# Message layer of a graph network: own-row products placed ahead of the loop, four late sums on chip, turnings in float32r

### What is the reference?

```python
edge_feat = jnp.concatenate([x[src], x[dst], edge_attr], axis=-1)
h = mish(edge_feat @ W1 + b1)
messages = mish(h @ W2 + b2)
agg = jax.ops.segment_sum(messages, dst, num_segments=x.shape[0])
u = mish(jnp.concatenate([x, agg], axis=-1) @ W3 + b3)
out = u @ W4 + b4
y = x + out                       # then a layer norm over the row
```

### Which lines change?

Own-row products are made before the loop (five) and in its first steps (three), and kept with their bias in a new buffer. The last four groups' sums stay on chip. The gathered rows, the identity and the loaded sums are float32r, in the loop and in the node update. The turning of the loaded sums and the addition of three late sums stand between the loop's last steps. After the loop only the half of W3 for the sums is multiplied; VectorE adds the own part, where ScalarE added the bias. The row additions of b4 and beta move between the steps of mish, and the product with W4 takes tiles 0 to 2 first, then 3, then 4.

```diff
-    LATE = 3
+    LATE = 4
+    OWN = [(m, f) for m in range(KF) for f in range(2)]
-        early, late = sb("early", [P, RING + 2, PT * D]), sb("late", [P, 6, PT * D])
+        gathered, ident_r = sb("gathered", [P, RING, PT * D], F32R), sb("ident_r", [P, P], F32R)
+        early, late = sb("early", [P, KF * WIDE]), sb("late", [P, 6, PT * D])
+        own_part = sb("own_part", [P, KF, NP])
...
+                pe.wait_ge(loaded["w3"], 16)
+                for m, f in OWN[0:5]:
+                    own_rows(m, f)
...
+                def begin(a):
+
+                    if a == 2:
+                        own_rows(*OWN[5])
+                        own_rows(*OWN[6])
+                    if a == 3:
+                        own_rows(*OWN[7])
+                        tab.need(pe, ("own",) + OWN[6])
...
-                                mm = pe.matmul(z1[:, c, j * P:(j + 1) * P], from_rows[ring][:, j, c * P:(c + 1) * P],
-                                               k.ident[:, :], is_transpose=True, start=(c % 2 == 0 and j == 0), stop=False)
+                                mm = pe.matmul(z1[:, c, j * P:(j + 1) * P].bitcast(F32R), from_rows[ring][:, j, c * P:(c + 1) * P],
+                                               ident_r[:, :], is_transpose=True, start=(c % 2 == 0 and j == 0), stop=False)
...
                 def between(a, n):
                     if a == 2:
                         pe.wait_ge(S["h1_ready"], n * PAIRS + (PAIRS - 1))
-                        own_rows(0, 0)
-                        own_rows(0, 1)
+                        for i in range(2):
+                            turn_sums(i)
                     if a == 3:
-                        own_rows(1, 0)
-                    if a == 4:
-                        own_rows(1, 1)
+                        pe.wait_ge(S["z2_ready"], n * PAIRS + (PAIRS - 1))
+                        for i in range(2, NT):
+                            turn_sums(i)
...
-                for m in range(2, KF):
-                    for f in range(2):
-                        own_rows(m, f)
-                        summed_rows(m, f)
+                for m, f in OWN:
+                    bank = node.open(pe, ("u", m, f))
+                    node.made(chain(pe, bank[:, 0:HALF], [(w3[1][:, c, m * P:(m + 1) * P], aggT[:, c, f * HALF:(f + 1) * HALF])
+                                                          for c in range(KF)]))
+                for tiles in (range(3), range(3, 4), range(4, NT)):
+                    for c in range(KF):
+                        pe.wait_ge(S["u_ready"], c + 1)
+                        for i in tiles:
...
+                    if a == 5:
+                        own.wait()
+                        node.need(dve, ("aggT", 2))
+                        node.need(dve, ("aggT", NT - 1))
+                        for w in range(LATE - 1):
+                            add_late(w, n)
...
+                        node.took(("u", m, f), dve.tensor_tensor(z[:, m, half], bank[:, 0:HALF], own_part[:, m, half], ALU.add))
```

More of the change, by code:

```diff
@@ L1419, in edge_layer @@
         index = [sb(f"index{a}", [P, 2, 2, PT], I32) for a in range(2)]
-        early, late = sb("early", [P, RING + 2, PT * D]), sb("late", [P, 6, PT * D])
-        from_rows = [early[:, a, :].rearrange("p (j d) -> p j d", j=PT) for a in range(RING)]
-        m1 = [early[:, RING + a, :] for a in range(2)]
+        gathered, ident_r = sb("gathered", [P, RING, PT * D], F32R), sb("ident_r", [P, P], F32R)
+        early, late = sb("early", [P, KF * WIDE]), sb("late", [P, 6, PT * D])
+        from_rows = [gathered[:, a, :].rearrange("p (j d) -> p j d", j=PT) for a in range(RING)]
+        m1 = [early[:, a * PT * D:(a + 1) * PT * D] for a in range(2)]
         z2, m2, h2 = ([late[:, 2 * n + a, :] for a in range(2)] for n in range(3))
@@ L1426, in edge_layer @@
         sum_rows = [sb(f"sum_rows{a}", [P, D // 2]) for a in range(2)]
-        late_sums = sb("late_sums", [P, LATE, KF, WIN])
+        own_part = sb("own_part", [P, KF, NP])
+        zero = own_part[:, 0, 0:D]
+        late_more = sb("late_more", [P, (LATE - 2) * KF * WIN])
+        late_sums = [cols(t[:, a * KF * WIN:(a + 1) * KF * WIN], WIN) for t in (w1_raw, late_more) for a in range(2)]
         b3 = sb("b3", [P, KF])
@@ L1431, in edge_layer @@
         st, mv, rstd = sb("st", [P, NT, 6]), sb("mv", [P, NT, 2]), sb("rstd", [P, NT])
-        late_flat, early_flat = late[:, :, :].rearrange("p a b -> p (a b)"), early[:, :, :].rearrange("p a b -> p (a b)")
+        late_flat = late[:, :, :].rearrange("p a b -> p (a b)")
         tables = {"src": cols(late_flat[:, 0:NT * D], D), "dst": cols(late_flat[:, NT * D:2 * NT * D], D)}
         rows = {n: ws[:, i, :] for i, n in enumerate(("b4", "gamma", "beta"))}
-        w3, w4 = (wd[:, :, :], rows_of(k.logc, KF)), rows_of(k.C, KF)
+        w3, w4 = (rows_of(k.logc, KF), rows_of(k.logc, KF)), rows_of(k.C, KF)
         z, uT = cols(late_flat[:, 0:KF * NP], NP), cols(late_flat[:, KF * NP:2 * KF * NP], NP)
-        agg, e = cols(early_flat[:, 0:NT * D], D), cols(early_flat[:, 0:KF * NP], NP)
-        aggT = cols(early_flat[:, KF * NP:KF * NP + KF * WIDE], WIDE)
-        parts = [Mish(z[:, m, :], e[:, m, :], uT[:, m, :]) for m in range(KF)]
+        agg = cols(gathered[:, :, :].rearrange("p a b -> p (a b)")[:, 0:NT * D], D)
+        aggT = cols(early[:, :], WIDE)
+        parts = [Mish(z[:, m, :], uT[:, m, :], uT[:, m, :]) for m in range(KF)]
         ps_z1 = [pb(f"z1p{a}", [P, KF * EDGE]) for a in range(2)]
@@ L1451, in edge_layer @@
             "x_ready", "late_added", "last_loaded", "last_cleared", "last_ready")}
-        loaded = {n: sem("loaded_" + n) for n in ("ws", "wd", "b1", "w2", "rows_b3", "w3", "w3b_w4")}
+        loaded = {n: sem("loaded_" + n) for n in ("ws", "wd", "b1", "w2", "rows", "b3", "w3", "w3b_w4")}
         zero_stored, src_stored, dst_stored, sum_stored, out_stored = (
@@ L1472, in edge_layer, with run_steps @@
                 tab.add((name, i), "vec")
+        for m, f in OWN:
+            tab.add(("own", m, f), "sca")
         node = Plan(sem("node_ready"), {"vec": sem("node_taken_vec"), "sca": sem("node_taken_sca")},
-                    {"A": bank_A, "B": bank_B, "C": bank_C})
+                    {"AB": bank_A + bank_B, "C": bank_C})
         for i in range(NT):
-            node.add(("aggT", i), "vec", "B")
-        for m in range(2):
-            for f in range(2):
[L1479 to L1485, removed]
+            node.add(("aggT", i), "vec" if i < 3 else "sca", "AB")
+        for m, f in OWN:
+            node.add(("u", m, f), "vec", "AB" if m < KF - 1 else "C")
+        for i in range(NT):
+            node.add(("w4", i), "vec", "AB")
         def sweeps(eng):
             return eng.value_load(k.sweeps[0:1, 0:1], min_val=0, max_val=MAXSWEEPS - 1)
-        def run_steps(eng, step, between=None):
+        def run_steps(eng, step, between=None, begin=None):
             n = sweeps(eng)
             for a in range(DEPTH):
+                if begin is not None:
+                    begin(a)
                 step(lambda add: a + add, lambda lag: (a - lag) // 2, a % 4, lambda lag: lag <= a, False)
@@ L1518, in _ @@
                 sp.dma_start(b2[:, :], k.dram["b2"][None, :].to_broadcast([P, D])).then_inc(S["loaded_once"], 16)
+                halves = k.dram["w3"].rearrange("(c p) n -> p c n", p=P)
+                sp.dma_start(w3[0], halves[:, 0:KF, :]).then_inc(loaded["w3"], 16)
+                sp.dma_start(b3[:, :], k.dram["b3_cols"]).then_inc(loaded["b3"], 16)
                 rows_used = LAST_EDGES // TPG
@@ L1527, in _ @@
                 for i in range(NT):
-                    sp.dma_start(k.agg[i * P:(i + 1) * P, :], zero[:, :]).then_inc(zero_stored, 16)
-                sp.dma_start(k.agg[NP:NP + WIN, :], zero[0:WIN, :]).then_inc(zero_stored, 16)
+                    sp.dma_start(k.agg[i * P:(i + 1) * P, :], zero).then_inc(zero_stored, 16)
+                sp.dma_start(k.agg[NP:NP + WIN, :], zero[0:WIN]).then_inc(zero_stored, 16)
                 for name, table, stored in (("src", k.src_table, src_stored), ("dst", k.dst_table, dst_stored)):
@@ L1552, in _ @@
                 n = run_steps(sp, step)
-                halves = k.dram["w3"].rearrange("(c p) n -> p c n", p=P)
-                sp.dma_start(w3[0], halves[:, 0:KF, :]).then_inc(loaded["w3"], 16)
                 for name in ("b4", "gamma", "beta"):
-                    sp.dma_start(rows[name], k.dram[name][None, :].to_broadcast([P, D])).then_inc(loaded["rows_b3"], 16)
-                sp.dma_start(b3[:, :], k.dram["b3_cols"]).then_inc(loaded["rows_b3"], 16)
+                    sp.dma_start(rows[name], k.dram[name][None, :].to_broadcast([P, D])).then_inc(loaded["rows"], 16)
+                tab.need(sp, ("own",) + OWN[-1])
                 sp.dma_start(w3[1], halves[:, KF:2 * KF, :]).then_inc(loaded["w3b_w4"], 16)
@@ L1565, in _ @@
                 for i in range(NT):
```

(115 more changed lines are left out.)

5 lines of the change are left out of this document (2 added, 3 removed).

### Where does the old version spend its time?

One profiled execution on the slowest core, in us unless ns is written; L12 is line 12 of the kernel. 1 busy time (PEld: TensorE's weight loads), 2 busy tenths in 40 slices (PEclk: granted clock), 3 DMA queues, 4 the chain that ended last, 5 costly groups with the idle time before them and its releaser, 6 DMA issues. The chain is left out here.

```text
span 1711.8 us, 25079 instructions
## 1 busy us (share of the span) xinstructions
PE 1584.9 (93%) x8514; PEld 1233.4 (72%) x8514; DVE 1197.6 (70%) x1915; ACT 1085.5 (63%) x1492; POOL 674.9 (39%) x496
## 2 busy tenths in 40 slices
PE   4889599999999999999987899999999999999986
PEld 4755396888688778967743777777777777777863
DVE  8987546565555656465532689888888888888854
ACT  8841426544554546355510799999999999999831
POOL 3420200120012001200304778788878888888100
PEclk9999699999999999999998999999999999999988
DMA  3001420022012201211035777777677777777310
GB/s 102 0 0 39 129 82 25 7 68 87 26 31 81 74 1 32 81 31 64 0 116 164 160 147 139 151 138 151 134 154 140 149 140 148 144 145 172 84 34 31
DMA packets 108086, 154.08 MB, mean 90 GB/s; under 512 B 42954, under 2 KB 48074, under 8 KB 107506
## 3 DMA queue, kind: packets, MB, share of 16 engines
q0 software_dynamic: 73872, 87.97, 26.3%
q1 hardware_dynamic: 34146, 65.21, 12.2%
HBM read 141.02 MB, written 11.86 MB: 89 GB/s over the span
## 5 line engine op out<-in xcount | busy, mean ns | idle before, releaser
L1622 POOL DMA_INDIRECT edge_early<-dst_table,edge_index x158 | 307.0, 1943 | 56.9 <-issue 54.8
L222 PE MATMUL edge_z2p<-edge_w_hi,edge_h_hi 128*128 128x512 f32 x628 | 257.0, 409 | 0.1
L222 PE MATMUL edge_z2p<-edge_w_hi,edge_h_lo 128*128 128x512 f32 x628 | 249.1, 397 | 0.0
L222 PE MATMUL edge_z2p<-edge_w_lo,edge_h_hi 128*128 128x512 f32 x628 | 249.1, 397 | 0.0
L1591 POOL DMA_INDIRECT edge_early<-src_table,edge_index x158 | 170.8, 1081 | 96.4 <-issue 35.9
L880 POOL TENSOR_TENSOR tr_r<-tr_r,tr_row_b 128x512 f32<-128x512 f32 x40 | 59.2, 1512 | 277.3 <-ACT C L1115 277.1
L869 POOL TENSOR_TENSOR tr_cw<-tr_cw_raw,tr_cw 32x1024 fp32r<-32x1024 f32 x8 | 19.0, 2369 | 358.1 <-ACT tr_cw L1076 358.1
L222 PEld LDWEIGHTS edge_z2p<-edge_w_hi,edge_h_hi 128*128 128x128 f32 x628 | 118.4, 189 | 53.9 <-issue 28.7
L222 PEld LDWEIGHTS edge_z2p<-edge_w_hi,edge_h_lo 128*128 128x128 f32 x628 | 118.5, 189 | 28.7
L222 PEld LDWEIGHTS edge_z2p<-edge_w_lo,edge_h_hi 128*128 128x128 f32 x628 | 118.6, 189 | 24.8
L1901 DVE TENSOR_TENSOR edge_late<-edge_z2p,edge_b 128x1024 f32<-128x1024 f32 x79 | 96.7, 1224 | 45.5 <-PE edge_z2p L222 45.2
(11 more groups left out here) (327 smaller groups left out, 3995.8 us busy)
## 6 DMA issues: line engine op xcount, KB each, us to landing
edge_attr<-in_attr_T SPq DMA_DIRECT2D x78, 128.0 KB
tr_w_raw<-in_m SPq DMA_DIRECT2D x8, 1024.0 KB, 5.3
agg<-edge_sum_rows POOLq DMA_DIRECT2D x37, 128.0 KB
tr_w_raw<-in_wv SPq DMA_DIRECT2D x4, 1024.0 KB, 5.3
tr_w_raw<-in_wq SPq DMA_DIRECT2D x4, 1024.0 KB, 5.3
tr_w_raw<-in_wk SPq DMA_DIRECT2D x4, 1024.0 KB, 6.6
tr_w_raw<-in_wo SPq DMA_DIRECT2D x4, 1024.0 KB, 7.1
tr_cw_raw<-in_cond_w SPq DMA_DIRECT2D x4, 768.0 KB, 5.8
```

The costliest lines, as they stand in the source:

```text
L222: mm = pe.matmul(out, a, b, start=(n == 0), stop=(n == last))
L1622: pool.indirect_dma_start(out=from_rows[ring][:, j, :], out_offset=None, in_=k.dst_table, in_offset=bass.IndirectOffsetOnAxis(ap=index[rin ...
```

### How long did it take before?

| what | before |
|---|---|
| time, median of 3 (lowest, highest) | 1715.35 us (1714.13, 1715.79) |
| profiled execution: its own time / its span | 1713.49 us / 1711.8 us |
| busy TensorE / VectorE / ScalarE / GpSimd | 1584.9 / 1197.6 / 1085.5 / 674.9 us |
| mean granted TensorE clock | 0.978 |
| last layer: first instructions, first turning of the loop | 882.6 us, 938.36 us |
| last turning of the loop, last sum of messages taken | 1607 us, 1639.4 us |

### What was predicted before the run?

The prediction took TensorE as the bound in the message loop, with ScalarE close behind; 1715 - 16 (loop) - 11 (earlier products) - 14 (first product to first tile) + 1 (start) = 1675 us, range 1658 to 1692.

### What happened to the run time?

The edit saved 1.7% of the run time.

The changed kernel takes 1686.06 us (median of four runs, 1684.47 to 1687.19), beside 1715.52 us for the kernel before, a ratio of 0.983 (95% interval 0.9815 to 0.9841): 29.5 us or 1.7% faster.

What follows compares the result with a forecast made beforehand.

Steps and rivals of the forecast that it cites:

- the term of the loop: Message loop: float32r turnings save an estimated 0.2 us a pair, between nothing and 0.4, over about 76 pairs: 16 us gained.
- First product to first tile: Node update, first product to first tile of the last product taken: about 29 instead of 43 us, 14 us gained.
- What follows the first tile: From the first tile of the last product to the end of the span: 18 us, unchanged.
- Earlier start of the products: Behind the loop: node update products start near 1639.5 instead of 1650.47 us, 11 us gained.
- Start: Ahead of the loop: five own-row products fill TensorE's 12.18 us wait, three go into first steps; about 1 us net lost.
- The rival that was named: Message loop: float32r turnings take twice the pitch, 0.9 us more a pair, 67 us in all, about 1758 us; slower: chance 0.04.

### Why the direction and the range were right, and the term of the loop was not

**Main cause.** The kernel became 29.5 us faster mainly because the own-row products of the node update, 17.2 us of TensorE time that stood near and behind the end of the loop, moved to its start, where TensorE had waited 12.2 us for gathered rows. With all of them put back behind the loop, the stretch from the last turning to the end took 99.5 us instead of 83.1: 16.4 of the 22 us that were gained there, out of 27.3 us between the two spans. (The time of that kernel was only 11.5 us longer, as its loop happened to run faster, by 6.4 us.) The other 5.6 us behind the loop are what the rest of the change gave there, and the last 5 us are the loop, through turnings in float32r.

**First product to first tile, forecast 14 us gained, measured 14.2.** The prediction had the time from the first update product to the first tile of the last product fall from 43 to 29 us, with the own-row products gone; it fell from 42.9 to 28.7. The size held, the path only in part, so that the close match is partly luck. The forecast added up TensorE's 17.2 us of products, mish of the fourth slice, and three tiles of the last product. A slice is a quarter of W3's columns. In the trace TensorE sets the time only for the first slice. After it VectorE and ScalarE work out mish slice by slice, one every 5.35 us, while TensorE makes the products of a slice in 4.3 us. The cap, a minimum that opens each slice's mish (VectorE), and the last product of the first tile (TensorE):

```profile
1644.25 0.49 DVE L1382 TENSOR_SCALAR edge_late<-edge_late 128x640 f32<-128x640 f32 x1
...
1649.60 0.49 DVE L1382 TENSOR_SCALAR edge_late<-edge_late 128x640 f32<-128x640 f32 x1
...
1654.95 0.49 DVE L1382 TENSOR_SCALAR edge_late<-edge_late 128x640 f32<-128x640 f32 x1
...
1660.30 0.49 DVE L1382 TENSOR_SCALAR edge_late<-edge_late 128x640 f32<-128x640 f32 x1
...
1664.88 1.12 PE L1777 MATMUL edge_z2p<-C,edge_late 128*128 128x512 f32 x2 [0.55 <-DVE edge_late L1397]
```

The fourth cap starts 3.7 us after TensorE had ended the last of these products, at 1656.6 us. With the own rows behind the loop again a slice takes TensorE 8.6 us, and TensorE was the bound there. About 5 us of the 14.2 come from the order of the last product: from its start to the first tile taken it was 13.9 us before, with all five tiles made together, and 8.9 us with three tiles first, in the kernel with the own rows behind the loop. No run changes that order alone. What follows the first tile was forecast to stay and stayed, at 18.4 us.

**Earlier start of the products, forecast 11 us, measured 7.7.** The load and the turnings did go between the last steps. The forecast said nothing of TensorE's clock. But with the own-row products gone TensorE waits 1.75 and 1.28 us ahead of the last two sums; the granted clock between 1620 and 1650 us was 0.77 of full speed, beside 0.94 before, and these sums took 3.68 us instead of 1.89 and 1.94 us instead of 1.00. That is 2.7 of the 3.3 us missing.

**Start, forecast 1 us lost, measured 0.5 gained.** Five own-row products filled the wait, and the loop's eighth turning came at 992.75 instead of 993.25 us. This difference is not settled: the first turning lay at 941.2 and 944.2 us in two kernels whose code is the same up to there.

**The loop, forecast 16 us, measured 4.8 in its 71 pairs and 7.2 in the kernel's time.** This is the step that missed. The prediction took 0.2 us a pair for the float32r turnings (TensorE's transposes of the gathered rows), an estimate between nothing and 0.4, and had ScalarE close behind TensorE, but as a busy share and not as a path. With the turnings in float32 again, and nothing else changed, the kernel took 1693.21 us: the turnings were worth 7.2 us. Their effect on TensorE was nearly as estimated: where TensorE is the bound, a pair takes 8.64 us with the one and 8.47 with the other, 0.17 us less. The pace of the changed kernel however did not follow: two pairs took 17.14 us instead of 16.94. What holds it there is a round between two engines that are both below 93% busy. In every second pair VectorE's product, copies, attribute split and cap, and then ScalarE's square, logarithm and exponential follow one another, each waiting for the one before, in 9.21 us. The other pair adds 7.94 us of ScalarE without a break. With only the two instructions of the attribute split (1.4 us) moved to where VectorE waits anyway, TensorE was busy for 500 of 500 us at 8.47 us a pair, though VectorE's instructions were about as slow as before. The kernel then took 1682.15 us, and with the float32 turnings put back as well 1692.79 us, so that the float32r turnings were worth 10.6 us.

**How long the round takes depends on where it falls in time.** The same loop body ran at 8.57 us a pair in the changed kernel's trace and at 8.47 in those of two kernels that differ in where the own-row products stand, and of one with three late sums instead of four. Where the pace was 8.57, VectorE's cast of the attributes took 641 ns, the second instruction of the split 744 and the cap of that round 0.84 us; where it was 8.47, 436 or 437, 690 and mostly 694 ns. I estimate from these rows that the round is shorter by 0.4 us there, so that two pairs would need 16.75 us by it, and TensorE with its 16.94 is the bound. GpSimd's durations, which the profile shows only roughly, differ too: its index copy took 1118 ns in the changed kernel and 377 in the one with the own rows behind the loop, its source gathers 1403 ns and 1055 to 1083, its target gathers 1627 and 1904 to 2006, so that the two engines' instructions met at other places. The Trainium skill, GPSIMD Engine Reference, section Specifications, says that GpSimd shares its SBUF interfaces with VectorE, and names as those that contend VectorE instructions in a 2-port performance mode or with two SBUF inputs. The trace agrees in part: these durations change together with the order in time, but VectorE's largest instruction with two SBUF inputs, the 128x1024 subtraction, took 1226 ns in all of these kernels. That GpSimd is the cause was not isolated, since no run takes its work away.

**The rival that was named, a float32r turning at twice the pitch and 1758 us, did not come about:** the pitch fell from 0.11 to (0.80 - 0.25)/7 = 0.08 us. The float32r product of 128 columns at 0.12 us said little of a turning of the same size.

By the stretches of the two traces the gain is 27.2 us, where 40 were forecast. The loop is 11.2 us short of its term and the earlier start of the products 3.3, less 1.5 at the start and 0.2 in the stretch to the first tile. The measured time, 1686.06 us, is 11 us above the 1675 forecast.

### What carries over to other kernels?

When the busiest engine of a software pipeline is made faster, look for the round of waits among the others before counting the gain: add up the instructions that release one another across two engines over one period, the ones that stand in every second step too, and compare that with the new period. An instruction of such a round that nobody in it needs (here a split for a later product) can be moved to the place where its engine waits. If such a move helps, look whether the durations in the round stayed as they were, since a shift in time alone changed the pace here too. Work that does not depend on the loop's result belongs into the wait ahead of the loop, and its worth is read where it used to stand: take away its time, and follow the chain that is left to the end.

### What did the runs show of the hardware?

- A 128x128 turning took 272 ns in float32 at a pitch of 0.11 us, and 249 ns in float32r at a pitch of 0.08 us, with the granted clock at 1.00, that is 2.4 GHz. The Trainium skill, TensorE: Matmul & The Clock Gate, section PE-mode transpose, gives about 275 ns for one of bfloat16 within a kernel. No run here has that type; the float32 turning took about as long, the float32r one less.
- The same cast of 128x512 on VectorE took 432 to 641 ns by its place in time, and the same loop body 8.47 or 8.57 us a pair. Four executions of the kernel with three late sums spread over 6.9 us, those of the other changed kernels over 1.4 to 3.2 us, and seven executions of the kernel before over 4.4 and 5.7 us.
- TensorE was busy for 7.4 of the 10 us from 1630 to 1640 in the changed kernel, and the granted clock there was 0.50 of full speed, the lower level of 1.2 GHz. The first eight instructions of the update, from 1637.45 on, took 4.08 us; at the full clock after 1650 us eight alike took 2.32 us.
